# First solve of a decoder layer: GpSimd's share of the columns, the time it begins, and scans that read PSUM

## What was changed

GpSimd gets 28 columns and VectorE 36. The first pivot of GpSimd's columns comes after scan 6 and the second after scan 11; the later ones stand in the middle of VectorE's elimination two steps ahead. GpSimd splits its first three updates in two parts, as VectorE does. The products of scans 5 to 12 are written over their replicas in PSUM, and the scans read them there; a bank is free when its scan has ended. The transposes come earlier among TensorE's replicas. The key rows, one operation before, become four that read PSUM, between the scans. ScalarE copies batch 1's keys to `orr`, the states all in one go, and the factors at other places.

```diff
         U = Akk[:].rearrange("p k (j g) -> p k j g", g=G)
-        GV = G - 20
+        GV = G - 28
...
         FRONT = (["k", "q", "ksum", "zb", "zf", ("rep", 0), ("rep", 1), "gh", ("rep", 2), ("rep", 3), ("rep", 4), "g2",
-                  "qT", ("rep", 5), ("rep", 6), "qss", ("rep", 7), ("tr", 0), ("tr", 1), ("rep", 8), ("rep", 9),
-                  ("tr", 2), ("tr", 3), ("rep", 10), ("tr", 4), ("rep", 11), ("rep", 12)],
+                  "qT", ("rep", 5), ("rep", 6), "qss", ("tr", 0), ("tr", 1), ("rep", 7), ("tr", 2), ("tr", 3),
+                  ("rep", 8), ("tr", 4), ("rep", 9), ("rep", 10), ("rep", 11), ("rep", 12)],
...
                 kind, n = item
                 if kind == "rep" and b and n >= KEPT:
                     return "rep_sb", n - KEPT + 1
+                if kind == "rep" and not b and n >= NK:
+                    return "kv_ready", n - NK + 1
                 return ("rep_used", NR * b + n + 1) if kind == "rep" else ("m_ready", state_read(b, n))
...
@@ -603,7 +604,7 @@
                     elif qd == 1:
                         pe.wait_ge(s["vx_sb"], 1)
                     else:
-                        pe.wait_ge(s["kx_sb"], qd - 1)
+                        pe.wait_ge(s["kxS_ready"], qd - 1)
...
             pe.wait_ge(s["ld_attn"], 16 * (N_ATTN - N_FIRST))
             for item in FRONT[0][11:]:
                 front(0, item)
-                if item == ("tr", 1):
+                if item == ("tr", 4):
                     context_values()
-                elif item == ("rep", 8):
+                elif item == ("rep", 9):
                     context_keys(range(2))
-                elif item == ("tr", 2):
+                elif item == ("rep", 10):
                     context_keys(range(2, NQ))
 
             for item in FRONT[1][:9]:
                 front(1, item)
-            pe.wait_ge(s["kx_sb"], NQ)
+            pe.wait_ge(s["kxS_ready"], NQ)
             front(1, ("rep", 0))
             pe.wait_ge(s["factors_kept"], DH - 1)
             for n in range(1, 3):
...
@@ -806,30 +807,36 @@
 
                 bank = {x: PS[:, front_bank(b, x), :] for x in FRONT[b]}
                 act.wait_ge(s["k_ready"], b + 1)
+                if b:
+
+                    act.wait_ge(s["kvec_ready"], b)
                 step(A(sq, bank["k"], ACT.Square), "ksq_ready")
                 if b:
-
-                    act.wait_ge(s["kv_ready"], DH * b)
-                    nc.scalar.copy(kbeta, bank["k"]).then_inc(s["kcp_ready"], 1)
+                    nc.scalar.copy(orr[:], bank["k"]).then_inc(s["kcp_ready"], 1)
                 act.wait_ge(s["ksum_ready"], b + 1)
                 rsqrt(kinv, bank["ksum"], "kinv_ready")
                 if b:
                     act.wait_ge(s["q_ready"], b + 1)
                     copy(qtok, bank["q"], "qcp_ready")
-                    factors(range(0, 1))
                 act.wait_ge(s["zb_ready"], b + 1)
                 step(A(beta, bank["zb"], ACT.Sigmoid), "beta_ready")
                 act.wait_ge(s["zf_ready"], b + 1)
+                if b:
+                    act.wait_ge(s["kv_ready"], DH * b)
                 step(A(fgt[:], bank["zf"], ACT.Sigmoid, bias=delta_col), "f_ready")
+                if b:
+                    factors(range(0, 1))
                 act.wait_ge(s["gh_ready"], b + 1)
                 copy(gateh, bank["gh"][0:DH, :], "ghc_ready")
                 if b:
                     act.wait_ge(s["qt_ready"], b + 1)
                     step(A(qsq, bank["qT"], ACT.Square), "qsq_ready")
-                    factors(range(1, 2))
+                    factors(range(1, 3))
                 act.wait_ge(s["g2_ready"], b + 1)
                 step(A(gateT[:, b, :], bank["g2"], ACT.Sigmoid), "gate_ready")
-                if not b:
+                if b:
+                    factors(range(3, 5))
+                else:
                     act.wait_ge(s["qt_ready"], b + 1)
                     step(A(qsq, bank["qT"], ACT.Square), "qsq_ready")
                 nc.scalar.preload_act_table_set(LNEXP)
@@ -950,39 +957,33 @@
             step(A(keysq[:], keysrw_sb[:, 0, :], ACT.Square), "keysq_ready")
             query_norms(0)
             regularised(0)
-            states(0, range(0, 3))
+            states(0)
 
             def context_keys(qds):
                 for qd in qds:
                     act.wait_ge(s["kx_ready"], qd + 1)
-                    A(kxS[0:96, qd, :], PS[0:96, 6 - qd % 2, 0:B * C], ACT.Identity,
-                      bias=cols_sb[0:96, 3 + NQ + qd:4 + NQ + qd]).then_inc(s["kxH_ready"], 1)
-                    step(A(kx[32:64, qd, :], PS[32:64, 6 - qd % 2, 0:B * C], ACT.Identity,
-                           bias=cols_sb[32:64, 3 + NQ + qd:4 + NQ + qd]), "kx_sb")
+                    step(A(kxS[0:96, qd, :], PS[0:96, 6 - qd % 2, 0:B * C], ACT.Identity,
+                           bias=cols_sb[0:96, 3 + NQ + qd:4 + NQ + qd]), "kx_sb")
 
             act.wait_ge(s["key_ready"], 1)
             copy(kE, PS[:, 6, 0:E], "kE_sb")
             act.wait_ge(s["vx_ready"], 1)
             copy(vx.rearrange("p k b n -> p (k b n)"), PS[:, 5, :], "vx_sb")
-            context_keys(range(2))
-            states(0, range(3, 5))
-            context_keys(range(2, NQ))
-            states(0, range(5, NM))
+            context_keys(range(NQ))
             front(1)
+            factors(range(5, 6))
             query_norms(1)
 
-            act.wait_ge(s["kxS_ready"], 1)
+            act.wait_ge(s["kxS_ready"], NQ)
             for b in range(B):
                 for qd in range(NQ):
-                    if b == 0 and qd:
-                        factors((range(2, 3), range(3, 4), range(4, 6))[qd - 1])
+                    if (b, qd) == (0, 1):
+                        factors(range(6, DH - 1))
                     for a in range(4):
                         A(KS[:, b, qd, a, :], f(kxS[:, qd, b * C:(b + 1) * C]), ACT.Copy,
                           scale=hmask[:, qd, a:a + 1]).then_inc(s["act_chain"], 1)
                         count["act_chain"] += 1
                 act.wait_ge(s["act_chain"], count["act_chain"])
-                if b == 0:
-                    factors(range(6, DH - 1))
                 copy(Kr[:, b, :, :, 0:CR].rearrange("p q a n -> p (q a) n"),
                      f(KS[:, b, :, :, P:C]).rearrange("p q a n -> p (q a) n"), "ks_ready")
             head_squares(0)
@@ -1080,19 +1081,21 @@
             step(Gp.tensor_tensor(rcomb[:], rcomb[:], keysrw_sb[:, 1, :], ALU.add))
             step(Gp.tensor_copy(rcH[:], rcomb[:]))
             step(Gp.tensor_tensor(rcL[:], rcomb[:], f(rcH[:]), ALU.subtract), "rc_ready")
-            pool.wait_ge(s["kE_sb"], 1)
-            step(Gp.tensor_tensor(cE[:], rb_row, kE, ALU.subtract), "cE_ready")
-
             pool.wait_ge(s["m_ready"], NM)
             Ml, Ul, GL, LT = M[:, :, :, GV:], U[:, :, :, GV:], G - GV, (DH - 1) * GV
             for k in range(DH):
                 n = DH - 1 - k
                 pool.wait_ge(s["last_pivot"], k + 1)
                 step(Gp.tensor_tensor(Ul[:, k, k:, :], Ml[:, k, k + 1:, :], bc(rpiv[:, GV:], 1, n + 1), ALU.mult))
-                if n:
-                    upd = tmp[:, LT:LT + n * (n + 1) * GL].rearrange("p (i j g) -> p i j g", i=n, j=n + 1)
-                    step(Gp.tensor_tensor(upd, bc(Ml[:, k, k + 1:DH, :], 2, n + 1), bc(Ul[:, k, k:, :], 1, n), ALU.mult))
-                    step(Gp.tensor_tensor(Ml[:, k + 1:, k + 1:, :], Ml[:, k + 1:, k + 1:, :], upd, ALU.subtract), "last_rows")
+                cut = k + 1 + (n // 2 if n >= 5 else n)
+                for i0, i1 in ((k + 1, cut), (cut, DH)):
+                    ni, nj = i1 - i0, DH + 1 - i0
+                    if not ni:
+                        continue
+                    upd = tmp[:, LT:LT + ni * nj * GL].rearrange("p (i j g) -> p i j g", i=ni, j=nj)
+                    step(Gp.tensor_tensor(upd, bc(Ml[:, k, i0:i1, :], 2, nj), bc(Ul[:, k, i0 - 1:, :], 1, ni), ALU.mult))
+                    step(Gp.tensor_tensor(Ml[:, i0:i1, i0:, :], Ml[:, i0:i1, i0:, :], upd, ALU.subtract),
+                         "last_rows" if i1 == DH else "pool_chain")
             yl = Ul[:, :, DH - 1, :]
             for j in range(DH - 1, 0, -1):
                 upd = tmp[:, LT:LT + j * GL].rearrange("p (i g) -> p i g", i=j)
@@ -1101,6 +1104,8 @@
             pool.wait_ge(s["qinv_ready"], 1)
             step(Gp.tensor_tensor(xsol[:].rearrange("p (g i) -> p i g", i=DH)[:, :, GV:], yl,
                                   bc(qinv[:, 0, GV:], 1, DH), ALU.mult), "solved_last")
+            pool.wait_ge(s["kE_sb"], 1)
+            step(Gp.tensor_tensor(cE[:], rb_row, kE, ALU.subtract), "cE_ready")
             pool.wait_ge(s["vx_sb"], 1)
             for b in range(B):
                 step(Gp.tensor_tensor(Vm[:, b, :, 0:DH], vx[:, 0, b, :].rearrange("p (h k) -> p h k", h=H),
...
-            def scans(b):
-
-                product(b, 0, places[0])
+            def scans():
+
+                def place(n):
```

(46 more changed lines are left out.)

## What the kernel has to compute

```python
# B, N, D = 2, 512, 128; 16 heads of dh = 8; l2norm, softmax etc. as usual
q, k, v = x @ Wq, x @ Wk, x @ Wv                  # split into heads; q and k l2-normalised
f = sigmoid(x @ Wf + delta); beta = sigmoid(x @ Wbet)
for t in range(N):                                # for every batch and head
    h_kk = f_t * h_kk + outer(beta_t * k_t, k_t)  # 8x8
    h_kv = f_t * h_kv + outer(beta_t * k_t, v_t)
    qs = solve(h_kk + diag_lamb, q_t)             # 30 steps of conjugate gradients
    o_t = qs @ h_kv
x = layernorm(x + rmsnorm_heads(o * sigmoid(x @ g1 @ g2)) * w @ Wo)
x = layernorm(x + cross_attention(x, ctx))        # ctx of 154 rows
x = layernorm(x + top4_of_16_experts(x))          # 128 -> 512 -> 128, gelu
```

## Where the time went without the edit

| what | value |
|---|---|
| time, median of 3 (lowest to highest) | 404.75 us (404.61 to 406.6) |
| the profiled execution, its span | 405.71 us, 403.2 us |
| PE, DVE, ACT, POOL busy | 353.0, 268.5, 208.6, 136.5 us |
| first to last scan of batch 0 on DVE | 14.99 to 36.88 us |
| first solve on DVE | 38.38 to 71.27 us |
| first solve on POOL | 38.82 to 71.46 us |

### Profiler output for the unedited kernel

One profiled execution on the slowest core, in us unless ns is written; L12 is line 12 of the kernel. 1 busy time (PEld: TensorE's weight loads), 2 busy tenths in 40 slices (PEclk: granted clock), 3 DMA queues, 4 the chain that ended last, 5 costly groups with the idle time before them and its releaser, 6 DMA issues. The chain is left out here.

```text
span 403.2 us, 6125 instructions
## 1 busy us (share of the span) xinstructions
PE 353.0 (88%) x1988; PEld 262.4 (65%) x1988; DVE 268.5 (67%) x532; ACT 208.6 (52%) x363; POOL 136.5 (34%) x146
## 2 busy tenths in 40 slices
PE   8995746778888799999888988999999999999994
PEld 4352112134434489999666776469889999999994
DVE  4899999878999889999868765554652131322315
ACT  3574479026275665555277326666765444444442
POOL 5911876402200067545222022022224353433500
PEclk9999565999999999999999989999899999999998
DMA  6000000001300003132210011011111322313220
GB/s 187 28 2 2 0 0 1 0 0 55 104 1 0 2 0 106 55 103 77 82 52 26 28 54 52 1 54 52 54 56 52 104 91 65 104 52 104 68 63 26
DMA packets 17110, 19.82 MB, mean 49 GB/s; under 512 B 6440, under 2 KB 8384, under 8 KB 17088
## 3 DMA queue, kind: packets, MB, share of 16 engines
q1 hardware_dynamic: 17088, 19.55, 15.9%
HBM read 19.01 MB, written 0.52 MB: 48 GB/s over the span
## 5 line engine op out<-in xcount | busy, mean ns | idle before, releaser
L635 PEld LDWEIGHTS PS<-wrep,hid 128*128 128x128 f32 x1024 | 134.9, 194 | 11.7 <-issue 1.7
L938 ACT ACTIVATE hid<-PS,b_sb 128x512 f32<-128x512 f32 x128 | 86.9, 687 | 105.6 <-PE PS L623 105.4
L635 PE MATMUL PS<-wrep,hid 128*128 128x128 f32 x1024 | 136.3, 277 | 0.4 <-ACT hid L938 0.4
L1126 POOL TENSOR_TENSOR w1H<-wrep,onesq 128x512 fp32r<-128x512 f32 x32 | 44.1, 1378 | 212.9 <-PE PS L623 191.8
L621 PE MATMUL PS<-x2H,w1H 128*128 128x512 f32 x126 | 61.0, 484 | 0.0
L1432 DVE SCALAR_TENSOR_TENSOR x<-PS,gslot,x 128x128 f32<-128x128 f32 x56 | 15.8, 344 | 60.6 <-PE PS L635 60.6
L623 PE MATMUL PS<-x2H,w1L 128*128 128x512 f32 x126 | 49.9, 396 | 0.0
L622 PE MATMUL PS<-x2L,w1H 128*128 128x512 f32 x126 | 49.9, 396 | 0.0
L1128 POOL TENSOR_TENSOR w1L<-wrep,w1H 128x512 fp32r<-128x512 f32 x32 | 46.7, 1459 | 2.5
L425 PE MATMUL PS<-xT_sb,wrep 128*128 128x512 f32 x52 | 28.8, 660 | 9.1 <-ACT PS L782 6.1
L623 PEld LDWEIGHTS PS<-x2H,w1L 128*128 128x128 f32 x126 | 24.0, 190 | 5.8
(11 more groups left out here) (257 smaller groups left out, 530.5 us busy)
## 6 DMA issues: line engine op xcount, KB each, us to landing
wrep<-in_w1T SPq DMA_DIRECT2D x32, 256.0 KB, 2.8
wrep<-in_w2T SPq DMA_DIRECT2D x32, 256.0 KB, 2.7
xT_sb<-in_xT SPq DMA_DIRECT2D x2, 256.0 KB, 2.6
x_sb<-in_xTok SPq DMA_DIRECT2D x1, 512.0 KB
b_sb<-in_b1T SPq DMA_DIRECT2D x32, 2.0 KB, 2.3
out<-x_sb SPq DMA_DIRECT2D x2, 256.0 KB, 2.8
xw_sb<-in_xw SPq DMA_DIRECT2D x1, 256.0 KB, 4.3
wqkv_sb<-in_wqkv SPq DMA_DIRECT2D x1, 192.0 KB, 2.4
```

Source lines behind the costliest of these rows:

```text
L635: last = mm(PS[:, y_bank(u) if bank is None else bank, t * P:(t + 1) * P], hid[:, u % 2, c, t * P:(t + 1) * P], w2_sb[:, u % 2, c, :], sta ...
L938: A(hid[:, u % 2, c, :], PS[:, h_bank(b, n), :], ACT.Gelu, bias=b1_sb[:, u % 2, c:c + 1]).then_inc(s["gelu_ready"], 1)
L1126: Gp.tensor_tensor(chunks(w1H), chunks(w1_sb), bc(onesq[:], 1, FC), ALU.mult).then_inc(wh_ready[k], 1)
```

## Expected

VectorE was taken as the bound in the solve: 3 us saved against 4.2 us of new waits gives 405.95 us in series; with a third of the waits covered, no change, 404.7 us, between 402.6 and 406.4 (within 0.5%: 0.63).

## Timing with the edit

Run time went up by 1.2%.

The changed kernel takes 409.98 us (median of 20 runs, 406.11 to 412.54) against 404.68 us of the kernel before, measured beside it: a ratio of 1.0116, 95% interval 1.0087 to 1.0145. The ratio is that of the means, 409.80 and 405.10 us, without one run of 412.54 us that fell into a slower state of the chip, so it is not quite the quotient of the medians. The changed kernel is slower. The profiled execution took 409.70 us with a span of 407.8 us, against 405.71 and 403.2.

A forecast was written before the change was run, and what follows sets the result against it.

The forecast's parts named there:

- saved work: VectorE in the solve: 3.5 us go with eight columns; key-row pieces, longer reciprocals and lost overlap add about 1.1.
- old waits that go: VectorE in the solve: shorter waits give back 0.6 us, part of the 3 us the work alone would save.
- new waits: VectorE in the solve: copied matrices 0.7 us, replica 11 1.6, GpSimd's third pivot 0.7, last factor 1.2; 4.2 us together.
- The wait for replica 11: VectorE's scans: stands for half a projection (of 1.39 us) and half a replica pair (of 1.88), 1.6 us.
- a third of the waits cover each other: VectorE's new waits in the solve: a third of the 4.2 us overlaps, hence no change instead of 405.95 us.
- The waits for the first pivot of GpSimd's columns: After scan 6 on VectorE: the transposed matrices are copied 0.7 us later than the pivot's place.
- for the last factor: VectorE's last pivot: ScalarE's table load (1.28 us) and key-mask copies (1.36 us) come first; half shows, 1.2 us.
- GpSimd's hold: Third pivot in the solve: GpSimd, idle until the second pivot, holds it back by an estimated 0.7 us.
- The eight columns: VectorE's elimination and substitution: some 374 elements a column at about 1.04 ns, plus reciprocals, save 3.5 us.
- All else: VectorE in the solve: four key-row pieces of about 0.55 us, longer reciprocals and lost overlap add about 1.1 us.
- That GpSimd's work would grow by 28/20 and GpSimd end last: Solve, strongest way to slower: 28/20 of 32.6 us plus 2.3 us waiting, ending at 75.5, gives 408.8 us; slower 0.15.
- That a shift of the solve's end passes on one to one: After the solve: what follows hangs on it, so any shift of its end reaches the kernel's time in full.

## Review

### Why the prediction was wrong

No change was forecast, 404.7 us within 402.6 to 406.4; the change made the kernel slower, 409.98 us against 404.68 (ratio 1.0116, 1.0087 to 1.0145). The forecast set 2.4 us of saved work and 0.6 us of old waits that go against 4.2 us of new waits, of which a third was to be covered. The trace shows 1.62 us of saved work and 1.21 us of old waits that went against 7.77 us of new ones. Without any cover the forecast's own sum was 405.95 us, still within its range: what failed first is the size of the waits, 3.57 us too small together (one of them put at nothing), then the cover of 1.4 us.

- **The main cause** is VectorE's waits for TensorE among the scans: 3.09 us for replica 11 and 1.21 us for replica 7, where the kernel before waited 0.61 us. With the last two key projections moved behind the last replica, and nothing else, the stretch from the first product to the solutions, which the change had made 4.94 us longer, got 2.87 us shorter, and the kernel took 407.51 us. With the order left alone and idle matmuls put into TensorE's pauses, its granted clock was 1.00 from 20 to 40 us, the stretch got 2.78 us shorter, and the kernel took 407.34. So the pauses of the new order cost twice, by themselves and by the clock behind them.
- **The wait for replica 11 was the term that was mis-sized most**: forecast 1.6 us, one projection and one replica at the pace of the kernel before; measured 3.09. The mechanism was right: at full clock, in the run with idle matmuls and in one with 20 columns on GpSimd, it was 1.78 us. In the changed kernel the granted clock fell behind a pause of 1.79 us (0.50 from 36 to 38 us), so that the projection took 1.22 us instead of 0.76 and two replicas 3.16 instead of 1.88; with idle matmuls it was 1.00 there, and without them in the run with 20 columns too, behind the same pause. The Trainium skill, TensorE: Matmul & The Clock Gate, section "What's actually happening", says that the low clock is the default and that activity releases the high one; the traces agree in part, with 0.50 without and 1.00 with idle matmuls, but not in the run with 20 columns.
- **The wait for replica 7 was missing from the sum**: the first two transposes were put ahead of it, and they wait for ScalarE to add to the diagonal. TensorE paused 1.86 us, ran the replica at a granted clock of 0.55 to 0.59, and VectorE stood 1.21 us. With idle matmuls in that pause the wait was gone.
- **That a third of the waits cover each other** did not happen. They stand in VectorE's own order, one behind the other, and VectorE ends the solve. With the 3.09 us taken out, by the two projections behind the last replica, the later waits stayed at 0.94, 0.24, 0.25 and 1.23 us. Only the waits for replica 7 and for the first pivot trade: 0.73 and 1.24 us in that run, 1.21 and 0.81 in the changed kernel.
- **The waits for the first pivot of GpSimd's columns**, which needs the copied matrices, **and for the last factor**, which ScalarE copies behind a table load and key masks, came out near the forecast: 0.81 us (forecast 0.7) and 1.23 (forecast 1.2, though half of the 2.64 us named would be 1.32). The first is in part luck, as it depends on the wait for replica 7. **GpSimd's hold** was forecast as 0.7 us for one pivot; it was 0.94, 0.24 and 0.25 for three.
- **The saved work** was forecast as 2.4 us, and was 1.62. The eight columns gave nearly what they should: 3.3 us by the run with 20 columns, 3.5 forecast. All else cost VectorE 1.68 us by the difference, against 1.1: the key rows 0.69 us more in four pieces than in one, the rest longer pivots and lost overlap.
- **That GpSimd's work would grow by 28/20 and GpSimd end last**, the way to slower that was named, at 408.8 us, did not happen, and that its number lies nearer to the measured time is luck. GpSimd's busy time in the solve grew from 25.3 to 30.7 us, by a fifth. It was done at 74.95 us (75.5 named), but after standing 7.46 us for the second pivot (2.3 named), and VectorE, at 76.25, ended last. With GpSimd back at 20 columns the kernel took 411.31 us, so the share is not what costs: it takes 3.3 us of work from VectorE and makes it wait 1.43 for GpSimd. The Trainium skill, GPSIMD Engine Reference, section "Performance versus the Vector engine", gives GpSimd about twice VectorE's time for such operations; the trace agrees: 1.38 us for 560 elements against 0.70 for 528.
- **That a shift of the solve's end passes on one to one** held nearly: 4.94 us there, 4.6 us in the span, though not step by step. Up to the score maxima of batch 0's cross attention the lag was 4.97 us, and behind them, at the experts' first operands, 6.23 us (145.78 against 139.55 us): TensorE's clock fell there as well (0.62 from 100 to 103 us, where the kernel before had 1.00). Some of it came back later; what brought it back was not tried.

Even without the waits nothing was won. A last run took out, by order alone, the four new waits that are not for GpSimd: the last two projections behind the last replica, replica 7 ahead of the transposes, the first pivot one scan later, and ScalarE's last factor ahead of its norms and key masks. Its solve ended 0.97 us earlier after its first product than in the kernel before, yet it took 405.70 us, 0.28% more (0.11% to 0.45%). There ScalarE's norms come later and with them the next batch's replicas and two idle matmuls of 1.88 us that the kernel makes on TensorE ahead of the transposes of the solutions; VectorE waits 2.10 us for these transposes instead of 0.82. Whether the rest would be a gain with the idle matmuls moved was not tried.

### What to carry to other kernels

When an engine that hardly waits is made to hand work back and forth inside its main loop, walk through the queue of the engine on the other side: what stands ahead of the item it will ask for next, and what does that wait for? Sum an in-order engine's waits in full, unless a second engine ends the stage or the later wait is for something that goes on meanwhile, as the first pivot's did; and price TensorE's answer at its half clock as well if the exchange leaves it idle. An early start of a helper gains no more than its first step if the second still waits for the loaded engine: GpSimd began about 10 us sooner, worked 7 us and then stood 7.46 us.

### What the runs showed of the hardware

- The same pause did not always cost the clock. Ahead of the score maxima TensorE was idle for 1.78 us in both kernels; in the kernel before the granted clock stayed at 1.00 (94 to 103 us), in the changed one it was 0.62 from 100 to 103 us. With the changed kernel's order and 20 columns on GpSimd the clock was 1.00 from 34 to 40 us behind a pause of 1.78 us, in the changed kernel's profile 0.50 to 0.97 behind one of 1.79. What sets this apart was not tried.
- One kernel's times spread with the clock, though not by it alone: of the changed kernel's runs the three fastest, 406.11 to 406.39 us, had a mean granted clock of 0.962 and those of 411.25 to 411.71 us one of 0.947 to 0.954, but three runs of 409.42 to 409.59 us had 0.962 too.
- Scans with their products in PSUM cost what scans from SBUF cost, 1.21 against 1.22 us, and GpSimd's operations beside them kept their pace (1.62 us for 672 elements beside scans, 1.44 for 588 beside the elimination).
